# x held as high and low part on the two halves of the array's rows, q and k slices in pairs, transposes by sets, another order of a step

## The chip, the cores and the metric

The kernel runs on the 8 cores of one Trainium2 chip. Each core works on half an image for itself; there is no traffic between cores. The metric is device time in microseconds of the slowest core, given as the median of the runs.

## What is computed

```python
x = x + window_attention(group_norm(x))        # x: 4 x 192 x 192 x 64, fp32

# group_norm: 32 groups over all pixels of an image, no scale or shift
# window_attention: roll by (-4, -4); windows of 64 tokens; 8 heads of 64
q = x_inp @ Wq; k, v = split(x_inp @ Wkv)
sim  = einsum('bhid,bhjd->bhij', q * SCALE, k) + pos_emb
attn = softmax(sim)
out  = einsum('bhij,bhjd->bhid', attn, v)
out  = out @ Wo + bo                            # then rolled back and added to x
```

## The kernel before

A core has 288 windows in 24 **steps** of 12. A step has 3 **slots** of 4 windows: 2 **sets** (the two halves of the core's rows) by 2 windows. Two steps make a **pair**.

The work opens with the statistics of the group norm, which read the whole image in 18 chunks. From then on x of a step is normalised (`normalise`, VectorE), written as a 16-bit high part (`high_part`, ScalarE) and a 16-bit low part, the rest (`low_part`, GpSimd; `first_low_part` on VectorE for the first two steps). The weights have high and low parts too. The three products high by high, low by high and high by low (`PARTS`) make one projection. In `x_hl` set 0 lies on partitions 0 to 63 and set 1 on 64 to 127, high and low parts in different columns.

TensorE's groups of matmuls, by the names used below:

- **V** (`project_v`, L736): v of one slot, 6 matmuls on 64 rows by 128 columns of the array, 512 columns streamed; the two sets use the two halves of the rows at once.
- **QK** (`project_qk`, L747): one 64-wide slice of q or of k of a pair of steps, 12 matmuls on 64 by 64 quarters, 384 columns streamed, four quarters at once.
- **S** (`scores`, L782): q by k of a slot, 64 matmuls on 64 by 64 quarters, 64 columns streamed, fp32.
- **T** (`transposes`, L796): the probabilities of a slot, 8 transposes on the full 128 by 128 array, 128 columns streamed, fp32.
- **O** (`weigh`, L815): probabilities by v, 64 matmuls like those of S.
- **OUT** (`output`, L832): the last projection of a step, 64 matmuls on quarters, 192 columns streamed.

Results go through a **ring** of four pairs of PSUM banks, used strictly in the program's order (`ring_uses`); a use waits until the fourth use ahead of it is read out (`wait_banks`). ScalarE reads out v, q, o, the transposes (`read_pt`) and every fourth slice of k, and makes the exponentials; VectorE reads the other k slices, adds positions to S (`add_positions`, L638), takes maxima, sums and reciprocals and adds the residual (`finish`); GpSimd subtracts the maximum (`below_max`), halves one of the two sums (`half_sums`) and makes the probabilities. SyncE's queue loads x by pairs (`load_x`), turns v between partitions by 8 DMAs a step (`turn_v`), stores the result and loads the residual.

All orders are written out by hand. In loop step n TensorE makes S of the step's three slots, T two slots later, O three slots later, OUT one step later, and in between the projections for later steps in the order of `AHEAD` (`FIRST` for those ahead of the loop). A loop step has three stretches, one a slot, called thirds here.

## Time and profile before

| | us |
|---|---|
| median of 3 runs | 532.09 (528.67 to 548.88) |
| the profiled execution: its time | 534.58 |
| the profiled execution: span of the slowest core (core 2) | 532.8 |
| busy in the span: TensorE, ScalarE, VectorE, GpSimd | 460.4, 406.3, 387.6, 364.7 |
| granted clock of the cores, mean | 0.993 to 1.000 |

The time holds 1.8 us outside of the span. A busy share is a mean over the span: the first 45 us are statistics, in which TensorE has almost nothing to do. Durations of one instruction hold a part that overlaps with the next; so what a group of matmuls costs is read from its start to the start of the next group.

### The profile page before, as it was taken

The page shows a single profiled execution, that of the slowest core. Times are in us where ns is not written, and L with a number is a line of the kernel's source. Part 1 is how long each engine was busy: PE and PEld are TensorE (multiplying, and loading weights), DVE is VectorE, ACT ScalarE, POOL GpSimd, SP SyncE. Part 2 cuts the span into 40 slices and gives each one's busy share as a digit, 9 for nine tenths or more (in the row PEclk, how much of TensorE's full clock was granted, in tenths as well). Part 3 has the DMA queues.
Part 4 walks back from the last instruction along what each step waited for, and adds up shares of the span by engine and source line. Part 5 has one row for each costly group of instructions (what it writes and reads, how often), then busy time and mean ns, then how long its engine had stood idle before and what let it go on. Part 6 is the DMA issues. An engine that isn't in the chain of part 4 may idle for free.

```text
span 532.8 us, 31733 instructions; the slowest of 8 cores (522.6 to 532.8 us)
## 1 busy us (share of the span) xinstructions
PE 460.4 (86%) x14074; PEld 347.8 (65%) x14074; DVE 387.6 (73%) x767; ACT 406.3 (76%) x846; POOL 364.7 (68%) x389
## 2 busy tenths in 40 slices
PE   0008889999999899999999999999999999999885
PEld 0003557768777577677777777776777777767774
DVE  2785697867967677777977877776786787686761
ACT  0206779888898688888988898898887889778653
POOL 0002288778777768768877777877877877677882
PEclk9999999999999899999999999999999999999989
DMA  8994542453354252353443345245334325325510
GB/s 205 327 308 90 149 121 64 122 153 86 100 151 107 78 151 70 115 153 82 122 133 101 99 138 135 85 119 156 81 100 136 101 73 151 94 62 152 134 37 17
DMA packets 40713, 64.70 MB, mean 121 GB/s; under 512 B 5632, under 2 KB 36352, under 8 KB 40576
## 3 DMA queue, kind: packets, MB, share of 16 engines
q1 hardware_dynamic: 40256, 61.88, 41.4%
q8 instruction: 111, 1.82, 1.5%
q10 hardware_dynamic: 320, 0.79, 0.6%
q14 instruction: 26, 0.21, 0.1%
HBM read 20.19 MB, written 4.72 MB: 47 GB/s over the span
## 4 chain that ended last, share of the span: by engine, by line
PE 79%; DMA 5%; issue 5%; POOL 4%; ACT 3%; DVE 2%; POOLq 0%; SPq 0%; ACTq 0%; DVEq 0%
PE ring L747 18%; PE ring L815 14%; PE ring L796 13%; PE ring L782 13%; PE ring L832 12%; PE ring L736 10%; DMA k_sb<-x_ch 5%; POOL e_in L359 2%; DVE stats L574 1%; POOL probs L378 1%; ACT q_sb L455 1%; ACT v_tok L479 1%; POOL e_half L369 1%; PE ring L719 0%; ACT e_sb L501 0%
## 5 line engine op out<-in xcount | busy, mean ns | idle before, releaser
L359 POOL TENSOR_TENSOR e_in<-s_pos,row_max 128x512 f32<-128x512 f32 x144 | 148.4, 1046 | 43.1 <-DVE row_max L647 40.0
L378 POOL TENSOR_TENSOR probs<-e_sb,row_inv 128x512 f32<-128x512 f32 x144 | 147.4, 1046 | 0.8 <-DVE row_inv L665 0.8
L747 PE MATMUL ring<-x_hl,w_qkv 64*64 64x384 f16 x2304 | 120.3, 327 | 8.5 <-issue 6.9
L638 DVE TENSOR_TENSOR s_pos<-ring,pos_up 128x512 f32<-128x512 f32 x144 | 92.4, 683 | 24.0 <-PE ring L782 23.9
L524 ACT ACTIVATE o_sb<-ring 128x512 f32<-128x512 f32 x144 | 79.1, 609 | 39.2 <-PE ring L815 38.5
L479 ACT ACTIVATE v_tok<-ring 128x512 f32<-128x512 f32 x144 | 78.9, 608 | 26.8 <-PE ring L736 21.2
L501 ACT ACTIVATE e_sb<-e_in 128x512 f32<-128x512 f32 x144 | 92.3, 665 | 8.1 <-POOL e_in L359 8.1
L369 POOL TENSOR_TENSOR e_half<-e_sb 128x256 f32<-128x256 f32 x72 | 52.8, 733 | 65.2 <-ACT e_sb L501 65.0
L815 PEld LDWEIGHTS ring<-pt_sb,v_sb 64*64 64x64 f32 x4608 | 76.6, 135 | 29.6 <-issue 28.0
L815 PE MATMUL ring<-pt_sb,v_sb 64*64 64x64 f32 x4608 | 86.4, 221 | 8.7 <-issue 6.9
L647 DVE TENSOR_REDUCE row_max<-s_pos 128x8 f32<-128x512 f32 x144 | 93.2, 675 | 0.0
L623 DVE COPY k_sb<-ring 128x384 f32<-128x384 f32 x144 | 71.2, 550 | 29.8 <-PE ring L747 29.8
L782 PEld LDWEIGHTS ring<-k_sb,q_sb 64*64 64x64 f32 x4608 | 79.2, 136 | 17.2 <-issue 12.3
L747 PEld LDWEIGHTS ring<-x_hl,w_qkv 64*64 64x64 f16 x2304 | 62.3, 107 | 37.6 <-issue 18.1
L782 PE MATMUL ring<-k_sb,q_sb 64*64 64x64 f32 x4608 | 83.4, 221 | 3.0 <-issue 1.7
L455 ACT ACTIVATE q_sb<-ring 128x384 f32<-128x384 f32 x192 | 82.3, 515 | 4.3 <-PE ring L747 4.3
L796 PE MATMUL ring<-ident,probs 128*128 128x128 f32 x576 | 80.4, 283 | 5.4 <-POOL probs L378 4.3
L511 ACT ACTIVATE pt_sb<-ring 128x512 f32<-128x512 f32 x144 | 81.8, 650 | 2.0 <-PE ring L796 2.0
L796 PEld LDWEIGHTS ring<-ident,probs 128*128 128x128 f32 x576 | 62.7, 143 | 26.5 <-issue 19.9
L832 PE MATMUL ring<-o_sb,w_out 64*64 64x192 f32 x1536 | 68.2, 325 | 1.8 <-ACT o_sb L524 1.2
L832 PEld LDWEIGHTS ring<-o_sb,w_out 64*64 64x64 f32 x1536 | 59.0, 133 | 7.6 <-issue 4.7
L678 DVE SCALAR_TENSOR_TENSOR y_sb<-ring,bo_sb,res 128x192 f32<-128x192 f32 x48 | 17.8, 412 | 62.3 <-PE ring L832 62.3
(39 smaller groups left out, 281.8 us busy)
## 6 DMA issues: line engine op xcount, KB each, us to landing
v_sb<-v_tok SPq DMA_DIRECT2D x192, 192.0 KB
k_sb<-x_ch SPq DMA_DIRECT2D x18, 512.0 KB, 8.8
x_in<-x_pairs SPq DMA_DIRECT2D x12, 384.0 KB, 4.0
res<-x_out SPq DMA_DIRECT2D x24, 192.0 KB, 3.5
out<-y_sb SPq DMA_DIRECT2D x24, 192.0 KB, 3.7
k_sb<-wkv ACTq DMA_DIRECT2D x2, 256.0 KB, 10.7
k_sb<-wq ACTq DMA_DIRECT2D x2, 128.0 KB, 8.9
e_in<-pos SPq DMA_DIRECT2D x2, 128.0 KB, 9.0
```

Of the source, the lines that this page charges most:

```text
L359: pool.tensor_tensor(e_in[:, w], s_pos[:, w], row_max[:, w, :, None].broadcast_to([P, HEADS, L]), ALU.subtract).then_inc(sub_made, 1)
L378: pool.tensor_tensor(probs[:, par, :, w, :], e_sb[:, par, w], row_inv[:, par, w, :, None].broadcast_to([P, HEADS, L]), ALU.mult).then_inc( ...
L455: nc.scalar.activation(head_rows(q_sb, pair, st, s), tokens_of(banks_of(use)[st]), ACT.Copy).then_inc(free_of(use), 1)
L479: nc.scalar.activation(v_tok[:, step % 2, :, tile, st, :], banks_of(use)[st][:, :].rearrange("p (s d) -> p s d", d=DH), ACT.Copy, scale=1. ...
L501: nc.scalar.activation(e_sb[:, slot % 2, w], e_in[:, w], ACT.Exp, scale=1.0 / SIM_UP).then_inc(exp_made, 1)
L638: nc.vector.tensor_tensor(s_pos[:, w].rearrange("p h (t s) -> p h t s", s=SLICES), banks_of(use)[w][:, :].rearrange("p (h s t) -> p h t s" ...
L647: nc.vector.reduce_max(row_max[:, w], s_pos[:, w], AX.X).then_inc(max_made, 1)
L747: last = mm(banks_of(use)[st][w * DH:(w + 1) * DH, 0:PAIR_TOK], w_qkv[r, w_part, col:col + DH], x_hl[r, pair % 2, x_part].rearrange("p (a ...
L782: last = mm(banks_of(use)[w][st * L:(st + 1) * L, h * L:(h + 1) * L], q_sb[r, pair % 2, st, tile, h, :], k_sb[r, pair % 2, st, tile, h, :] ...
L796: last = nc.tensor.transpose(banks_of(use)[half][:, h * P:(h + 1) * P], probs[:, slot % 2, half * HALF + h].rearrange("p w j -> p (w j)"), ...
L815: last = mm(banks_of(use)[w][st * DH:(st + 1) * DH, h * L:(h + 1) * L], v_sb[r, step % 2, h, tile, st, :], pt_sb[r, h, st * L:(st + 1) * L ...
L832: last = mm(banks_of(use)[st][w * C:(w + 1) * C, 0:SET_TOK], w_out[r, s, :], o_sb[r, s, w].rearrange("p a h t -> p (a h t)"), start=s == 0 ...
```

## The change

- **x stacked.** `x_in` holds one step for both sets, with the same 64 channels on both halves of the partitions: x is loaded twice (two DMAs of 192 KB a step in place of one of 384 KB a pair; `x_steps` for `x_pairs`), two steps deep as against two pairs. `normalise` and `high_part` work on 768 columns a step in place of 384. The low part takes the place of one copy: VectorE makes that of set 0 on partitions 64 to 127, GpSimd that of set 1 on 0 to 63, 384 columns each. PE waits for both (`x_made` is two semaphores).
- **V**: 2 matmuls on all 128 rows (high and low at once, by the high weights), then 2 on 64 rows (high by the low weights), in place of 6.
- **QK**: 4 matmuls on 128 rows by 64 columns, then 4 on quarters, in place of 12. In the loop two uses of the ring go together, the stacked matmuls of both first; the bank of the second is waited for ahead of the quarters of the first.
- **T**: 16 transposes of 64 rows (one set) by 128 columns with 64 columns streamed, each set to its bank, in place of 8 on the full array. One fill of the ring in place of two, so both `read_pt` and O wait for all of it.
- **Order of a step**: TensorE starts a step with S; ScalarE reads v tiles 0 and 1, k slices 0, 1, 2 and q slices 2, 3; VectorE reads q slices 0, 1, k slice 3 and v tile 2. Semaphores of the softmax are split by window. `FIRST` keeps its order, without pairs.

The diff's core:

```diff
-AHEAD = (("v", 0), ("v", 1), ("q", 0), ("k", 0), ("v", 2), ("q", 1), ("k", 1), ("k", 2), ("q", 2), ("q", 3), ("k", 3))
+AHEAD = (("v", 0), ("q", 0), ("k", 0), ("v", 1), ("q", 1), ("k", 1), ("k", 2), ("q", 2), ("v", 2), ("k", 3), ("q", 3))
...
-                for i, (x_part, w_part) in enumerate(PARTS):
+                for st in range(SETS):
+                    mm(banks_of(use)[st][:, :], x_hl[:, (step // 2) % 2, st, at:at + P],
+                       w_qkv[:, 0, 2 * INNER:3 * INNER], start=True, stop=False)
+                for st in range(SETS):
+                    r = slice(st * C, (st + 1) * C)
+                    last = mm(banks_of(use)[st][:, :], x_hl[r, (step // 2) % 2, st, at:at + P],
+                              w_qkv[r, 1, 2 * INNER:3 * INNER], start=False, stop=True)
...
+                for use in uses:
+                    wait_banks(pe, use)
+                    for st in range(SETS):
+                        for w in range(WIN):
+                            mm(banks_of(use)[st][w * DH:(w + 1) * DH, 0:PAIR_TOK], weights(slice(0, P), 0, use),
+                               window(slice(0, P), use, st, w), start=True, stop=False)
+                for use in uses:
                     for st, w in CORNERS:
                         r = slice(st * C, (st + 1) * C)
+                        last = mm(banks_of(use)[st][w * DH:(w + 1) * DH, 0:PAIR_TOK], weights(r, 1, use),
+                                  window(r, use, st, w), start=False, stop=True)
+                    last.then_inc(ring_filled, 1)
...
-                for half in range(2):
-                    for h in range(HALF):
-                        last = nc.tensor.transpose(banks_of(use)[half][:, h * P:(h + 1) * P],
-                                                   probs[:, slot % 2, half * HALF + h].rearrange("p w j -> p (w j)"),
-                                                   ident[:, :])
-                    last.then_inc(ring_filled, 1)
+                for h in range(HEADS):
+                    for st in range(SETS):
+                        r = slice(st * L, (st + 1) * L)
+                        last = nc.tensor.transpose(banks_of(use)[st][:, h * L:(h + 1) * L],
+                                                   probs[r, slot % 2, h].rearrange("p w j -> p (w j)"), ident[r, r])
+                last.then_inc(ring_filled, 1)
...
+                scores(slot)
                 project(part(step, 0))
-                scores(slot)
-                project(part(step, 1))
+                project(part(step, 1), part(step, 2))
                 weigh(slot - 3)
-                project(part(step, 2))
                 transposes(slot - 2)
+                scores(slot + 1)
                 project(part(step, 3))
-                scores(slot + 1)
-                project(part(step, 4))
+                project(part(step, 4), part(step, 5))
                 weigh(slot - 2)
-                project(part(step, 5))
                 transposes(slot - 1)
-                project(part(step, 6))
-                project(part(step, 7))
+                project(part(step, 6), part(step, 7))
                 scores(slot + 2)
+                project(part(step, 8))
                 weigh(slot - 1)
-                project(part(step, 8))
-                project(part(step, 9))
-                project(part(step, 10))
+                project(part(step, 9), part(step, 10))
                 transposes(slot)
                 output(step - 1)
```

TensorE, at the passage from the last slices of a step through the transposes of its first slot. Before (L747 is QK, L796 T, L832 OUT; `ring_0` and `ring_1` are the two banks of a pair, `x4` counts equal rows):

```order
L747 MATMUL ring_0<-x_hl,w_qkv 64x384
L747 MATMUL ring_1<-x_hl,w_qkv 64x384
L796 MATMUL ring_0<-ident,probs 128x128 x4
L796 MATMUL ring_1<-ident,probs 128x128 x4
L832 MATMUL ring_0<-o_sb,w_out 64x192
L832 MATMUL ring_1<-o_sb,w_out 64x192
```

Now, from the last two transposes of the second third on (L844 is T, L780 the stacked matmuls of two uses of QK, L785 their quarters):

```order
L844 MATMUL ring_0<-ident,probs 128x64
L844 MATMUL ring_1<-ident,probs 128x64
L780 MATMUL ring_0<-x_hl,w_qkv 64x384 x2
L780 MATMUL ring_1<-x_hl,w_qkv 64x384 x2
L780 MATMUL ring_0<-x_hl,w_qkv 64x384 x2
L780 MATMUL ring_1<-x_hl,w_qkv 64x384 x2
L785 MATMUL ring_0<-x_hl,w_qkv 64x384
L785 MATMUL ring_1<-x_hl,w_qkv 64x384
```

A transpose writes 64 columns and alternates between the banks; a use of QK has two forms of matmul one behind the other, where it had one.

VectorE, the first third of a loop step and the beginning of the second. Before (L598 `normalise`, L638 `add_positions`, L647 `maxima`, L659 `sums`, L665 `inverses`, L623 `read_k`):

```order
L598 TENSOR_SCALAR x_in<-x_in,gn_tab 128x384
L638 TENSOR_TENSOR s_pos<-ring_0,pos_up 128x512
L638 TENSOR_TENSOR s_pos<-ring_1,pos_up 128x512
L647 TENSOR_REDUCE row_max<-s_pos 128x8
L659 TENSOR_REDUCE row_sum<-e_sb 128x8
L647 TENSOR_REDUCE row_max<-s_pos 128x8
L659 TENSOR_REDUCE row_sum<-e_half 128x8
L665 RECIPROCAL row_inv<-row_sum 128x16
L623 COPY k_sb<-ring_0 128x48x8
L623 COPY k_sb<-ring_1 128x48x8
```

Now the first third (L655 `add_positions`, L665 `maxima`, L613 `read_q`, L677 `sums`, L684 `inverses`):

```order
L655 TENSOR_TENSOR s_pos<-ring_1,pos_up 128x512
L655 TENSOR_TENSOR s_pos<-ring_0,pos_up 128x512
L665 TENSOR_REDUCE row_max<-s_pos 128x8
L613 COPY q_sb<-ring_0 128x48x8
L613 COPY q_sb<-ring_1 128x48x8
L665 TENSOR_REDUCE row_max<-s_pos 128x8
L677 TENSOR_REDUCE row_sum<-e_half 128x8
L677 TENSOR_REDUCE row_sum<-e_sb 128x8
L684 RECIPROCAL row_inv<-row_sum 128x16
```

A slice is now read between the two maxima; `normalise` has moved to the second third.

## Rows read from the trace of the kernel before

**Rows 1.** The page: busy time by engine, and the chain that ended last.

```profile
PE 460.4 (86%) x14074; PEld 347.8 (65%) x14074; DVE 387.6 (73%) x767; ACT 406.3 (76%) x846; POOL 364.7 (68%) x389
...
PE 79%; DMA 5%; issue 5%; POOL 4%; ACT 3%; DVE 2%; POOLq 0%; SPq 0%; ACTq 0%; DVEq 0%
```

**Rows 2.** Timeline, TensorE, four beginnings of OUT: start us, us, matmuls.

```profile
90.63 1.19 PE L832 MATMUL ring<-o_sb,w_out 64*64 64x192 f32 x22
...
306.58 0.72 PE L832 MATMUL ring<-o_sb,w_out 64*64 64x192 f32 x12
...
325.06 1.21 PE L832 MATMUL ring<-o_sb,w_out 64*64 64x192 f32 x24
...
481.12 1.16 PE L832 MATMUL ring<-o_sb,w_out 64*64 64x192 f32 x19
```

**Rows 3.** Busy us (instructions) of PE, PEld, DVE, ACT, POOL over those 20 steps.

```profile
90.63:481.12 390.49, 376.64 (x11720) 286.58 (x11721) 298.72 (x599) 331.71 (x699) 301.95 (x319) 1.00 0.41 113
```

**Rows 4.** Waits of TensorE from 62 to 486 us: total us, times, longest.

```profile
PE ring L747 <- issue: 6.9, 7, 2.5
```

**Rows 5.** Timeline, TensorE, one loop step: start us, us to the last end.

```profile
270.88 1.16 PE L782 MATMUL ring<-k_sb,q_sb 64*64 64x64 f32 x64
271.98 0.82 PE L736 MATMUL ring<-w_qkv,x_hl 64*128 64x512 f16 x6
...
273.71 0.67 PE L747 MATMUL ring<-x_hl,w_qkv 64*64 64x384 f16 x12
274.31 1.09 PE L796 MATMUL ring<-ident,probs 128*128 128x128 f32 x8
275.33 0.68 PE L747 MATMUL ring<-x_hl,w_qkv 64*64 64x384 f16 x12
275.84 1.10 PE L782 MATMUL ring<-k_sb,q_sb 64*64 64x64 f32 x64
276.87 0.82 PE L736 MATMUL ring<-w_qkv,x_hl 64*128 64x512 f16 x6
...
280.92 1.17 PE L747 MATMUL ring<-x_hl,w_qkv 64*64 64x384 f16 x24
281.92 1.10 PE L782 MATMUL ring<-k_sb,q_sb 64*64 64x64 f32 x64
282.85 1.16 PE L815 MATMUL ring<-pt_sb,v_sb 64*64 64x64 f32 x61
```

**Rows 6.** One line's instructions: ns min/median/max, first and last start us.

```profile
L796 PEld LDWEIGHTS ring<-ident,probs x576: 137/141/230, 72.3 to 523.7; 128*128 128x128 f32 x192
...
L782 PEld LDWEIGHTS ring<-k_sb,q_sb x4608: 129/135/228, 59.7 to 511.4; 64*64 64x64 f32 x192
...
L815 PE MATMUL ring<-pt_sb,v_sb x4608: 212/218/311, 76.3 to 525.4; 64*64 64x64 f32 x192
```

**Rows 7.** Groups by form on VectorE: busy us, mean ns, idle before.

```profile
L638 DVE TENSOR_TENSOR s_pos<-ring,pos_up 128x512 f32<-128x512 f32 x144 | 92.4, 683 | 24.0 <-PE ring L782 23.9
...
L598 DVE TENSOR_SCALAR x_in<-x_in,gn_tab 128x384 f32<-128x384 f32 x24 | 12.4, 523 | 0.0
...
L604 DVE TENSOR_TENSOR x_hl<-x_in,x_hl 128x384 f16<-128x384 f32 x2 | 1.0, 555 | 0.2 <-ACT x_hl L438 0.2
```

**Rows 8.** Timelines of VectorE, TensorE and SyncE's queue, ahead of the loop.

```profile
43.67 0.87 DVE L598 TENSOR_SCALAR x_in<-x_in,gn_tab 128x384 f32<-128x384 f32 x2
44.74 1.03 DVE L604 TENSOR_TENSOR x_hl<-x_in,x_hl 128x384 f16<-128x384 f32 x2 [0.20 <-ACT x_hl L438]
...
45.52 2.63 PE L736 MATMUL ring<-w_qkv,x_hl 64*128 64x512 f16 x12
...
59.73 1.16 PE L782 MATMUL ring<-k_sb,q_sb 64*64 64x64 f32 x64 [0.96 <-ACT k_sb L467]
...
51.87 7.35 SPq L307 DMA_DIRECT2D v_sb<-v_tok  x8
```

**Rows 9.** Timeline, TensorE, the last transposes; in brackets the idle time before.

```profile
523.02 1.09 PE L796 MATMUL ring<-ident,probs 128*128 128x128 f32 x8 [0.96 <-POOL probs L378]
```

More of the change, by code:

```diff
@@ L130, in build @@
     RESBUF = 2
[L132 removed]
+    use_of = ring_uses(STEPS)
     ctx = ExitStack()
@@ L236, in free_of, with wait_filled @@
             return ring_free[use_of[use] % PAIRS]
-        def wait_filled(eng, use, but=0):
-            wait(eng, ring_filled, fills_of[use] - but)
+        def wait_filled(eng, *uses):
+            wait(eng, ring_filled, max(use_of[use] for use in uses) + 1)
         def wait_banks(eng, use):
@@ L286, in _, with load_x @@
         def _(sp):
-            def load_x(pair):
-                sp.dma_start(x_in[:, pair % XBUF], x_pairs[pair]).then_inc(x_loaded[pair % XBUF], 16)
+            def load_x(step):
+                if step >= STEPS:
+                    return
+                for made in x_made:
+                    wait(sp, made, step - XBUF + 1)
+                for copy in range(2):
+                    sp.dma_start(x_in[copy * C:(copy + 1) * C, step % XBUF].rearrange("p a n -> p (a n)"),
+                                 x_steps[step]).then_inc(x_loaded[step % XBUF], 16)
             def load_residual(step):
@@ L298, in turn_v @@
             def turn_v(step):
-                wait_read(sp, ("v", step, TILES - 1))
+                for tile in range(TILES):
+                    wait_read(sp, ("v", step, tile))
                 if step >= 2:
@@ L762, in project @@
+                    last.then_inc(ring_filled, 1)
+            def project(*uses):
+                if uses[0] is None:
+                    return
+                if uses[0][0] == "v":
+                    use, = uses
+                    _, step, tile = use
+                    if tile == 0:
+                        for made in x_made:
+                            wait(pe, made, step + 1)
+                    wait_banks(pe, use)
                     project_v(use)
                 else:
-                    project_qk(use)
+                    if any(s == 0 for _, _, s in uses):
+                        for made in x_made:
+                            wait(pe, made, 2 * uses[0][1] + 2)
+                    project_qk(uses)
```

370 lines of the change are left out of this document (183 added, 187 removed).

## The prediction

> **What bounds the kernel now.** First the page: the chain that ended last runs 79% over TensorE, no other engine has over 4% of it, and 5% is "issue" [rows 1]. Then the timeline of TensorE, by the beginnings of OUT, of which there is one a step: 20 steps from 90.63 to 481.12 us, so 19.52 us a step, and 18.48 in a short one (306.58 to 325.06) [rows 2]. Over the same 20 steps TensorE is busy 18.83 us a step, ScalarE 16.59, GpSimd 15.10, VectorE 14.94 [rows 3]. So a step lasts as long as TensorE's groups, and the 1.04 us between the mean and the short step are waits. The list of TensorE's waits has most of them under "issue", 7 of them with 6.9 us and up to 2.5 us at once for QK alone [rows 4]: stops with no other engine behind them. The change leaves the count of instructions about as it is (per step 586 matmuls before; 572 now), so I leave these waits as they are. What is worth something is the sum of TensorE's groups in a step, from start to start.
>
> **The prices** are all in one step's timeline [rows 5]. S with quarters before and behind it: 281.92 to 282.85, 0.93 us for 16 rounds of four matmuls, 0.058 a round. S that is followed by V: 275.84 to 276.87, 1.03; so leaving one form of the array for another costs 0.10. S between two V: 270.88 to 271.98, 1.10; entering S costs 0.07 more. Two QK behind T: 280.92 to 281.92, 0.50 a use, three rounds of 0.16 and next to nothing for entering (one QK from T to S, 275.33 to 275.84, has 0.51); QK followed by T: 273.71 to 274.31, 0.60, again 0.10 for leaving. T: 274.31 to 275.33, 1.02; less 0.10 for leaving and some 0.05 for entering, eight transposes of 0.109 each.
>
> **The stacked products** save no streaming. QK before: 12 matmuls, four at once, three rounds. Now 4 matmuls take all rows and half the columns, two at once, which is two rounds, and the quarters one: three again. V before: three rounds of two. Now two matmuls on the whole array one after the other, and one round of two: three. I take 0. That two stacked ones run side by side on the two halves of the columns no row shows, but four quarters do, and two of them share the same rows; if they didn't, 2 rounds of 0.16 on 8 uses a step would be 2.6 us a step, the far end.
>
> **The transposes** go from 8 with 128 columns streamed to 8 rounds of two with 64. S's round is fp32 with 64 columns too: 0.058. So 8 x (0.109 - 0.058) = 0.41 us a slot, 1.22 a step. What could hold a round longer is the loading of weights, now two loads of 128 columns a round. A load for T is recorded with 141 ns, one of 64 fp32 columns for S with 135 [rows 6], and S gets four of those into each 0.058 round. So the round by S; the other end is today's 0.109, no gain.
>
> **Changes of form.** Before, a step has 12: three times into V and out of it, three times into T and out. The new order has again 12 of that kind (V to QK and T to S among them), and 8 more at which the columns stay and only the rows change: three inside V (all rows, then half), four inside the QK groups, and one from O to the stacked QK of the last third. Price: 0.10 for leaving, 0.01 for entering, since all of these but one enter V or QK: 0.11, so 0.88 a step. No row shows a change of the rows alone; every change of today's also changes the columns. The ends are 0 and 0.17 (0.10 with S's 0.07).
> The Trainium skill says in TensorEngine Tiling (Array Packing), section Tiling Modes, Key Properties, that a change of the tiling mode drains TensorE, while a change of the tile in one mode does not. For changes of the columns the trace agrees (0.10), for rows alone no row here shows it. By the rule the extra 0.88 stands; without it a step is 0.88 shorter, which is the first rival.
>
> **A step on TensorE** thus changes by -1.22 + 0.88 = -0.34 us, 20 steps by -6.8 us. In the steps behind 481 us there is no QK, and T waits for GpSimd (0.96 us before the last T [rows 9]); a shorter T only waits longer. I count nothing there, nor in the first step.
>
> **The other engines.** VectorE takes on a second copy in `normalise` (two of 384 columns last 0.87 together, so 0.44 more [rows 8]), the low part (0.50, 1.0 us for two [rows 7]) and two reads of V of the size of an addition of positions (92.4 us over 144, 0.64 each [rows 7]): 2.2 us more, 17.1 a step. ScalarE loses two reads and gains one copy; GpSimd keeps its work. TensorE's step of 18.48 - 0.34 = 18.1 plus 1.0 of waits still covers VectorE; if the cover is gone, see below. The tightest place I find is the last third: S ends, VectorE does two additions and two reads of V, 4 x 0.64 = 2.6 us, and only then has T the bank of V; TensorE meanwhile has V, O and a QK pair, with changes of form 0.85 + 1.07 + 1.2 = 3.1 us. So 0.5 us are left.
>
> **Queues.** SyncE now waits for the low part of step n + 3 ahead of `turn_v` for step n + 1. That low part stands at the end of the loop step before, and `turn_v` has to wait for v tile 2 in the last third anyway: nothing. Ahead of the loop it does count: `load_x(4)` waits for the low part of step 2, which ScalarE makes ready only behind q slice 5, and `turn_v(0)` is behind it. Today it begins at 51.87 and lasts 7.35 us [rows 8]; some 10 us later it would be done by 70, while the first O is at 76.3 [rows 6]. Hidden; from 7 us more on, each would count.
>
> **Ahead of the loop.** Today `normalise` begins at 43.67, the first V at 45.52, the first S at 59.73, after 0.96 us of waiting for the last k [rows 8]. Twice the columns in `normalise` and `high_part` and the low part of GpSimd put the first V 0.9 us later. The 16 single uses of QK have two changes of rows each, 16 x 2 x 0.11 = 3.5, the V 0.3. Part of this lies in waits for readers that are there today. Ends 0.9 and 4.7; I take 2.8, the middle.
>
> **Sum:** -6.8 + 2.8 = -4.0 us. The profiled execution took 534.58 (span 532.8 and 1.8 around it), so 530.6; the median of the runs, 532.09, is 2.5 lower: 528 us.
>
> **Rivals.**
> First, a change of rows alone is free. For it: no row shows one, and loads for the other half of the rows could go ahead. Then a step gains the full 1.22 and the opening costs 0.9: -24.4 + 0.9, 508.6 us; half free, 518.
> Second, slower: the loads of weights set T's round. For it: each round loads 128 columns twice. Against it: 141 ns beside 135 for half the columns. If the round stays 0.109, T gains nothing, and 20 x 0.88 + 2.8 = +20.4 gives 552 us; from a round of 0.09 on it is over 2%.
> The Trainium skill says in TensorE: Matmul & The Clock Gate, LDWEIGHTS (loading the stationary operand), that a load lasts by its columns and not by its rows, at 1.2 columns a ns; as an estimate from that page 107 ns for 128 columns, so T would not gain. The rows speak against that rate, as 128 columns are recorded only 6 ns longer than 64 [rows 6].
> Third, VectorE becomes the bound. For it: 17.1 of 18.1 us, and reads of q, k and v now stand between its maxima, on which GpSimd waits. It waits 24.0 us for S today [rows 7], 1.0 a step; with that it has 18.1 too, and any further wait is TensorE's. At 0.6 us a step: +12, 540 us. Over 2% from 0.75 a step on.
> Fourth, stacked matmuls do not run side by side: +2.6 a step, 580 us.
>
> **How the numbers follow.** The forecast 0.37, its own range 520 to 536; rows free or partly free 0.30; loads bound 0.14; VectorE 0.17; not side by side 0.02. A measurement of this kernel can tell about 2% from no change, so faster is below 521.4 and slower above 542.7. Faster: 0.04 of the forecast, 0.29 of the first rival: 0.33. Slower: 0.13 of the second, 0.06 of the third, 0.02 of the fourth: 0.21. Within 2%: 0.46. The range from 506 to 549 leaves out some 0.05 below, and above 0.09 of the second rival and the fourth.
>
> **What would show it.** T from its start to the next group 0.61 us; if it is near 1.0, the second rival. V 0.85 and a QK pair 1.1 to 1.2; if V stays at 0.75 and the pair at 1.0, rows are free. A QK pair of 1.6 would be the fourth. The beginnings of OUT 18.1 apart in short steps and 19.2 in the mean; if the groups have these prices and the steps are longer, TensorE's waits name VectorE or its readers. The first V at 46.4, the first S at 62.5. I would be wrong altogether if the stops under "issue" grow or go away, since they are 1 us a step and I let them stand.

## The result and the profile after

| | before | after |
|---|---|---|
| median of 4 runs, us | 531.19 (528.67 to 548.88) | 543.17 (542.04 to 544.25) |
| the profiled execution, us | 534.58 | 543.31 |

The ratio is 1.0241, 95% interval 1.0193 to 1.0290: the changed kernel is slower by about 12 us; whether by more than 2% the interval leaves open. The forecast was 528.0 with a range from 506 to 549: the result lies within the range, but on the other side of no change. Some executions are slower at a lower granted clock on part of the cores (on the chip of experiments 1 to 3 nearly all, there mostly on cores 4 to 7); ratios leave them out, as here the 548.88, and the traces of experiments 1 and 2 are read on one of the cores 0 to 3.

The page of the changed kernel, busy time by engine, the queue that brings instructions, and the chain that ended last:

```profile
PE 458.3 (85%) x13738; PEld 327.2 (60%) x13738; DVE 448.7 (83%) x835; ACT 396.9 (73%) x800; POOL 383.0 (71%) x391
...
q8 instruction: 108, 1.77, 1.4%
...
PE 77%; issue 7%; DMA 5%; DVE 5%; POOL 3%; ACT 1%; SPq 0%; ACTq 0%; DVEq 0%; POOLq 0%
```

In the chain TensorE has 77% where [rows 1] has 79, "issue" 7 instead of 5 and VectorE 5 instead of 2.

The timeline of TensorE on the slowest core (start, us to the last end, count): the first OUT, one short loop step from its OUT to the next, the 21st OUT, and the last.

```profile
95.01 1.69 PE L878 MATMUL ring<-o_sb,w_out 64*64 64x192 f32 x36
...
193.93 2.83 PE L878 MATMUL ring<-o_sb,w_out 64*64 64x192 f32 x64
196.58 1.11 PE L828 MATMUL ring<-k_sb,q_sb 64*64 64x64 f32 x64
197.62 0.60 PE L756 MATMUL ring<-w_qkv,x_hl 128*128 128x512 f16 x2
198.16 0.39 PE L760 MATMUL ring<-w_qkv,x_hl 64*128 64x512 f16 x2
198.48 0.84 PE L780 MATMUL ring<-x_hl,w_qkv 128*64 128x384 f16 x8
199.25 0.52 PE L785 MATMUL ring<-x_hl,w_qkv 64*64 64x384 f16 x8
199.60 1.10 PE L861 MATMUL ring<-pt_sb,v_sb 64*64 64x64 f32 x64
200.63 0.71 PE L844 MATMUL ring<-ident,probs 64*128 64x64 f32 x16
201.28 1.16 PE L828 MATMUL ring<-k_sb,q_sb 64*64 64x64 f32 x64
...
211.99 0.54 PE L878 MATMUL ring<-o_sb,w_out 64*64 64x192 f32 x5
...
487.30 1.52 PE L878 MATMUL ring<-o_sb,w_out 64*64 64x192 f32 x31
...
533.48 4.85 PE L878 MATMUL ring<-o_sb,w_out 64*64 64x192 f32 x64 [1.18 <-ACT o_sb L512]
```

From start to start: V (L756, L760) 197.62 to 198.48, 0.86 (expected 0.85); a pair of QK (L780, L785) 198.48 to 199.60, 1.12 (1.1 to 1.2); T (L844) 200.63 to 201.28, 0.65 (0.61); the short step 193.93 to 211.99, 18.06 (18.1). Every price came out to within 0.04 us. But the 20 steps took 392.29 us, 19.61 each, where 19.2 was expected. The busy time of these steps, the answer to [rows 3] (columns PE, PEld, DVE, ACT, POOL, then the granted clock), and TensorE's waits over 62 to 486 us, the answer to [rows 4]:

```profile
95.01:487.30 392.29, 372.58 (x11445) 270.54 (x11441) 350.89 (x658) 323.11 (x661) 317.27 (x320) 1.00 0.44 122
```

```profile
PE ring L828 <- issue: 12.4, 18, 1.7
PE ring L861 <- issue: 3.1, 7, 0.9
PE ring L780 <- issue: 3.0, 3, 1.9
```

The same view of before has, beside the QK row of [rows 4], 6.1 us in O and 1.7 in S: 14.7 in these three. Now it is 18.5, mostly in S.

Set against the sum, by the slowest core of each trace:

| stretch | before | after | difference | predicted |
|---|---|---|---|---|
| to the first OUT | 90.63 | 95.01 | +4.4 | +2.8 |
| 20 steps | 390.49 | 392.29 | +1.8 | -6.8 |
| from there to the end | 51.7 | 54.2 | +2.5 | 0 |

All three are worse than predicted; the middle by 8.6 us, more than the other two together. These are the slowest cores. In the mean over the eight cores the differences are +5.3, -1.3 and +3.3: the steps gained a little, 5.5 us less than predicted, and the two ends together cost about as much more. 20 steps at their short step would be 369.6 before and 361.2 after. So on these cores the time above the short step rose from 20.9 to 31.1 us, by 10.2, and that took the gain of 8.4 and more. The experiments are about this time first, then about the two ends.

### The profile page after: what moved, and what is told of

It is laid out like the page before. It is cut to its first block, busy times and chain, and to the rows that moved or that the text cites. A ratio compares the mean times of both kernels' runs of the same rounds, so it can differ in the third digit from the quotient of the medians.

```text
span 541.5 us, 31361 instructions; the slowest of 8 cores (528.7 to 541.5 us)
## 1 busy us (share of the span) xinstructions
PE 458.3 (85%) x13738; PEld 327.2 (60%) x13738; DVE 448.7 (83%) x835; ACT 396.9 (73%) x800; POOL 383.0 (71%) x391
## 4 chain that ended last, share of the span: by engine, by line
PE 77%; issue 7%; DMA 5%; DVE 5%; POOL 3%; ACT 1%; SPq 0%; ACTq 0%; DVEq 0%; POOLq 0%
PE ring L780 13%; PE ring L861 13%; PE ring L828 12%; PE ring L878 12%; PE ring L844 8%; PE ring L785 8%; PE ring L756 7%; DMA k_sb<-x_ch 5%; PE ring L760 4%; POOL probs L372 1%; DVE stats L564 1%; POOL e_in L353 1%; DVE s_pos L655 1%; DVE row_max L665 1%; POOL e_half L363 0%
## 5 line engine op out<-in xcount | busy, mean ns | idle before, releaser
L353 POOL TENSOR_TENSOR e_in<-s_pos,row_max 128x512 f32<-128x512 f32 x144 | 157.4, 1094 | 72.4 <-DVE row_max L665 65.8
L372 POOL TENSOR_TENSOR probs<-e_sb,row_inv 128x512 f32<-128x512 f32 x144 | 153.4, 1085 | 5.2 <-DVE row_inv L684 4.9
L655 DVE TENSOR_TENSOR s_pos<-ring,pos_up 128x512 f32<-128x512 f32 x144 | 92.5, 683 | 35.7 <-PE ring L828 34.5
L491 ACT ACTIVATE e_sb<-e_in 128x512 f32<-128x512 f32 x144 | 87.5, 656 | 19.7 <-POOL e_in L353 19.4
L665 DVE TENSOR_REDUCE row_max<-s_pos 128x8 f32<-128x512 f32 x144 | 97.5, 679 | 1.7
L861 PE MATMUL ring<-pt_sb,v_sb 64*64 64x64 f32 x4608 | 84.8, 220 | 7.6 <-issue 3.8
L861 PEld LDWEIGHTS ring<-pt_sb,v_sb 64*64 64x64 f32 x4608 | 79.5, 135 | 17.3 <-issue 12.9
L780 PE MATMUL ring<-x_hl,w_qkv 128*64 128x384 f16 x768 | 83.7, 333 | 4.4 <-issue 3.0
L467 ACT ACTIVATE v_tok<-ring 128x512 f32<-128x512 f32 x98 | 53.3, 599 | 39.1 <-PE ring L760 26.5
L447 ACT ACTIVATE k_sb<-ring 128x384 f32<-128x384 f32 x136 | 60.5, 509 | 7.2 <-PE ring L785 3.8
L381 POOL TENSOR_TENSOR x_hl<-x_in,x_hl 64x384 f16<-64x384 f32 x24 | 22.5, 940 | 60.1 <-ACT x_hl L433 59.9
L844 PE MATMUL ring<-ident,probs 64*128 64x64 f32 x1152 | 51.2, 228 | 6.2 <-issue 5.2
L785 PE MATMUL ring<-x_hl,w_qkv 64*64 64x384 f16 x768 | 52.2, 338 | 0.5 <-issue 0.5
L780 PEld LDWEIGHTS ring<-x_hl,w_qkv 128*64 128x64 f16 x768 | 34.7, 109 | 29.0 <-issue 15.9
L844 PEld LDWEIGHTS ring<-ident,probs 64*128 64x128 f32 x1152 | 41.5, 138 | 16.6 <-issue 13.5
```

Of the source, the lines that this page charges most:

```text
L353: pool.tensor_tensor(e_in[:, w], s_pos[:, w], row_max[:, w, :, None].broadcast_to([P, HEADS, L]), ALU.subtract).then_inc(sub_made[w], 1)
L372: pool.tensor_tensor(probs[:, par, :, w, :], e_sb[:, par, w], row_inv[:, par, w, :, None].broadcast_to([P, HEADS, L]), ALU.mult).then_inc( ...
L491: nc.scalar.activation(e_sb[:, slot % 2, w], e_in[:, w], ACT.Exp, scale=1.0 / SIM_UP).then_inc(exp_made[w], 1)
L655: nc.vector.tensor_tensor(s_pos[:, w].rearrange("p h (t s) -> p h t s", s=SLICES), banks_of(use)[w][:, :].rearrange("p (h s t) -> p h t s" ...
L665: nc.vector.reduce_max(row_max[:, w], s_pos[:, w], AX.X).then_inc(max_made[w], 1)
L780: mm(banks_of(use)[st][w * DH:(w + 1) * DH, 0:PAIR_TOK], weights(slice(0, P), 0, use), window(slice(0, P), use, st, w), start=True, stop=F ...
```

## The experiments

Times are medians; a ratio is to the kernel before on the same chip. In each row of busy time the first column is the stretch of 20 steps from OUT to OUT, PE's count over 20 the matmuls of a step.

**1. T by sets alone, on the kernel before.**

```diff
-                for half in range(2):
-                    for h in range(HALF):
-                        last = nc.tensor.transpose(banks_of(use)[half][:, h * P:(h + 1) * P], ...)
-                    last.then_inc(ring_filled, 1)
+                for h in range(HEADS):
+                    for st in range(SETS):
+                        r = slice(st * L, (st + 1) * L)
+                        last = nc.tensor.transpose(banks_of(use)[st][:, h * L:(h + 1) * L], ...[r], ident[r, r])
+                last.then_inc(ring_filled, 1)
```

> The kernel before with one part of the change alone: the transposes T by sets on half the rows (16 a slot instead of 8 on the full array, one fill of the ring instead of two, O waits for both read_pt). Theory A (the groups' prices are as predicted and PE's own time sets the step; what was lost lies in stops inside groups, in the opening and in the end): T becomes 0.64 us from its start to the next group instead of 1.03, so a short step falls from 18.48 to about 17.3 us; of the 24 us that 20 steps would give, some 4 to 8 come back as stops in O and S, and 1 to 2 us in the last slots, where O now waits for all of T: 508 to 520 us. Rival B (the readers and VectorE set the step in either order, so PE's groups may shrink as they like): 526 to 533 us. Rival C (T by sets is itself the loss): 535 us or more.

Measured: 542.0 us beside 539.2 for before. Core 3, its steps and its longest waits (L813 is O, L746 QK, L796 T here):

```profile
89.80:484.39 394.59, 361.31 (x12200) 275.60 (x12201) 299.21 (x599) 331.95 (x699) 301.32 (x319) 1.00 0.39 112
```

```profile
PE ring L813 <- issue: 13.3, 16, 1.7
PE ring L746 <- issue: 5.9, 9, 1.6
PE ring L830 <- ACT q_sb L455: 5.4, 12, 0.5
PE ring L796 <- issue: 4.3, 6, 1.3
```

TensorE is busy 15 us less than in [rows 3], and the steps take 4 us more. All that T gave was taken by waits, most of them stops that name no other engine: the steps less their busy time, 33.3 us here, are 13.9 in [rows 3]. Theory A had 4 to 8 us for this growth, and it is 19. The median span of cores 0 to 3 is 531 to 535 us in the four runs, beside 525 to 528 in six of seven runs of before. So the time lies on the side of rival C: in the order of before T by sets alone is a loss, though by the stops and not by a longer T.

**2. T on the full array again, on the changed kernel**; the diff is the first one backwards, with the fills by halves.

> The changed kernel with one part undone: T on the full array again, by halves of the heads, in two fills, O starting on the first half. Theory A: T costs 1.22 us a step more, 24 us over 20 steps, and gives back part of it, since a long T with few instructions now stands between O and S (stops inside groups fall from 14 to 22 us to about 10) and the last slots are less serial (1 to 2 us): 550 to 562 us. Rival B (readers set the step): 541 to 546 us. Rival C (T by sets is the loss): below 537 us.

Measured: 552.3 us in the median and 542.0 in the fastest of six runs; the median span of cores 0 to 3 is 536 to 538 us in every run. Core 2:

```profile
96.28:485.14 388.86, 386.61 (x10961) 283.11 (x10961) 351.97 (x658) 326.13 (x660) 317.24 (x320) 1.00 0.46 122
```

TensorE is busy 386.61 of 388.86 us; "issue" is down to 2.1 us. The step is 19.44 us in the mean and 19.19 in a short one, 1.14 more than in the changed kernel, which is T's price for three slots (3 x 0.38). T by sets is worth that 1.14 in a short step and nothing in the mean. The 542.0 is the time of rival B, but not for its reason: TensorE waits for no reader in these steps.

**3. What a stop is.** Behind the last product of the changed kernel stand 512 matmuls of 64 columns and 512 of 256, without a wait:

```diff
+            for width in (1, 4):
+                for _ in range(8):
+                    for h in range(0, HEADS, 1):
+                        for w, st in CORNERS:
+                            ...
+                            mm(banks[w][st * L:(st + 1) * L, h0 * L:(h0 + width) * L], q_sb[r, 1, st, 0, h, :], ...)
```

> The changed kernel, and behind its last product two stretches without any wait, whose results nobody reads: eight rounds of the 32 matmuls of S with 64 columns, then eight rounds of the same number with 256 columns. Theory A (PE's code comes in blocks of 256 recorded instructions, and one block takes about 2.4 us to come): the narrow stretch, which is 8 rounds of 1.03 us without stops, shows a stop at every 254 or so recorded instructions, so that each such block takes 2.4 to 2.6 us instead of about 2.05; the wide stretch shows none over 0.1 us. Rival (the stops inside groups come from banks, semaphores or memory traffic of the other engines): no stop at a fixed distance in either stretch, as the other engines stand still by then.

Timeline of TensorE of this kernel on core 4 (granted clock 1.00 in this stretch), and its instruction queue; ScalarE, VectorE and GpSimd have ended by the second row:

```profile
543.97 2.86 PE L915 MATMUL ring<-k_sb,q_sb 64*64 64x64 f32 x178 [0.96 <-DVE y_sb L697]
548.04 2.09 PE L915 MATMUL ring<-k_sb,q_sb 64*64 64x64 f32 x128 [1.21 <-issue]
552.06 2.09 PE L915 MATMUL ring<-k_sb,q_sb 64*64 64x64 f32 x128 [1.93 <-issue]
555.80 33.94 PE L915 MATMUL ring<-k_sb,q_sb 64*64 64x64 f32 x590 [1.65 <-issue]
```

```profile
q8 instruction: 116, 1.90, 1.5%
```

Between two stops stand exactly 128 matmuls, with their 128 loads of weights 256 instructions. TensorE runs them in 2.09 us and then stands still for 1.65 and 1.93: a block takes 4.02 and 3.74 us from stop to stop (2.4 to 2.6 were expected). On the eight cores together such a block takes 3.47 to 4.02 us, 3.73 in the mean of 16. The last 78 narrow and all 512 wide matmuls run without one. The queue's packets fit: 1.90 MB in 116 packets is 16.4 KB each, 64 bytes for each of 256 instructions; the changed kernel has 27,476 matmuls and loads, and 108 packets, 254 for a packet. So TensorE's code comes in blocks of 256 instructions, and one that it runs through faster than these 3.5 to 4.0 us ends in a stop.
The Trainium skill says in Advanced Engine Details and Errata, section ISA Cache, that a line of an engine's instruction cache is 16 KB, 256 instructions. The 128 matmuls and their loads agree with the size; the 3.74 and 4.02 us are this run's.

The loop shows the same distance. When TensorE's matmuls and loads are counted through in the trace of the changed kernel, all 30 of its stops over 0.15 us in the 20 steps lie at the same place in a block of 256, give or take one instruction, and they hold 19.6 of the 19.7 us in which TensorE is not busy there. In the kernel before these are 15 stops and 13.2 of 13.9 us. From start to start, which also counts what the recorded durations overlap, the matmuls at these places come 27.5 us later in all than the same matmuls in the median of the 20 steps, and 18.3 in the kernel before: 9.2 us more, which is most of the 10.2 by which the time above the short step grew.

That changes how a step is read. 586 matmuls with their loads are 4.6 blocks, as an estimate at 3.73 us 17.1 us a step; 572 are 4.5 and 16.7; 610 are 4.8 and 17.8; 548 are 4.3 and 16.0. The short steps have 18.48 us before and 18.06 now, so in the mean of a step the code comes only just in time. What follows, that blocks with S and O in them, which run in 2 to 3 us, lose time that blocks with OUT, V or QK don't give back, is inferred.

**4. Half the code in S and O.** In both kernels one matmul of 128 columns takes two heads, with the first head's weights: the same columns stream, and S and O compute something else for every second head. The edit for O is alike.

```diff
-                for h in range(HEADS):
+                for h in range(0, HEADS, 2):
...
-                        last = mm(banks_of(use)[w][st * L:(st + 1) * L, h * L:(h + 1) * L],
-                                  q_sb[r, pair % 2, st, tile, h, :], k_sb[r, pair % 2, st, tile, h, :],
+                        last = mm(banks_of(use)[w][st * L:(st + 1) * L, h * L:(h + 2) * L],
+                                  q_sb[r, pair % 2, st, tile, h, :], k_sb[r, pair % 2, st, tile, h:h + 2, :],
```

> The changed kernel with S and O in half as many matmuls: one matmul of 128 columns takes two heads with the first head's weights, so the columns that stream stay as they are and S and O compute something else for every second head. PE has 96 matmuls a step fewer on record for S and as many fewer for O (380 instead of 572). Theory A (PE's instructions come in blocks of 256, a block takes about 4 us to come, and 572 matmuls with their weight loads are 4.5 blocks a step, which is 18 us): with 3 blocks a step the stops inside groups vanish, and 20 steps run at the sum of their groups, 17.5 to 18.2 us, or at VectorE's 17.1 where that is more: 512 to 524 us. Rival (the steps are long because the readers in their new order hold PE up, and the stops are only where that shows): 536 to 545 us, with waits for ScalarE, VectorE or GpSimd in the place of the stops.

> The same edit on the kernel before: S and O in half as many matmuls of 128 columns (every second head computes something else), 394 matmuls a step instead of 586. Theory A: without stops the steps run at the sum of their groups, 18.3 to 18.6 us instead of 19.4, so 20 steps are 16 to 22 us shorter: 510 to 517 us; and the difference to the changed kernel with the same edit shows what the change would be worth in a step if the code came in time (predicted: 0.34 us a step, 7 us in all, less what the opening and the end take back). Rival: 526 to 533 us.

Measured: the changed kernel 507.3 us, ratio 0.9545 [0.9486, 0.9604]; the kernel before 505.3 us, 0.9517 [0.9458, 0.9576]. The steps, first of the changed kernel, then of before:

```profile
96.97:452.30 355.33, 355.25 (x7604) 242.90 (x7600) 346.75 (x658) 319.28 (x661) 315.76 (x320) 1.00 0.48 133
```

```profile
90.10:454.12 364.02, 363.89 (x7881) 266.86 (x7881) 297.42 (x598) 329.79 (x699) 301.58 (x319) 1.00 0.42 120
```

TensorE is busy for the whole of both stretches, and no stop is left. The steps are 17.77 and 18.20 us: 0.43 apart, the difference that the short steps of the two kernels have as well (0.34 was predicted). So the sum of the groups was right, and it is what a step lasts once the code is in time: 8.7 us over 20 steps. Both kernels came out faster than expected, since S and O got 0.05 us shorter each, which I had not counted. But even here the changed kernel is 2.1 us slower in all: its first OUT comes at 96.97 instead of 90.10, and this with the end takes back the 8.7.

**5. T by sets and half the code, on the kernel before**, the diffs of 1 and 4 together.

> The kernel before with T by sets, and S and O in half as many matmuls of 128 columns (every second head computes something else), 418 matmuls a step. With all its matmuls T by sets gave the kernel before nothing (its stops rose from about 13 to 25 to 30 us in 20 steps). Theory A: with the code in time T by sets gives its 1.2 us a step: 17.2 to 17.6 us a step, or VectorE's 17.1 with a little more, so 15 to 25 us less than the kernel before with the same edit: 490 to 502 us. Rival B (VectorE at 17.1 us and the readers bound the step by themselves): no more than 8 us less than the kernel before with the same edit, with waits of PE for VectorE and GpSimd on record.

Measured: 508.3 us, ratio 0.9573 [0.9504, 0.9642]. Its steps and TensorE's waits (L830 is OUT, L746 QK):

```profile
87.03:451.47 364.44, 349.82 (x8361) 256.99 (x8361) 296.05 (x599) 329.99 (x699) 301.39 (x319) 1.00 0.44 120
```

```profile
PE ring L830 <- ACT q_sb L455: 9.7, 21, 0.5
PE ring L746 <- ACT o_sb L523: 3.7, 18, 0.2
```

TensorE is busy 14 us less than in the run above, and the steps are no shorter. Rival B has the time right and the engine wrong: it is ScalarE's reading of the banks that OUT and QK now wait for. In the order of before a shorter T is worth nothing even with the code in time. With as many matmuls, T by sets and the new order the steps take 17.73 us (the second run of experiment 6) instead of 18.22; that run differs in more than the order, so that the order alone is not shown.

**6. Products on rows of their own, not stacked**, on the changed kernel, with its S and O and then with half their code:

```diff
-                    mm(banks_of(use)[st][:, :], x_hl[:, (step // 2) % 2, st, at:at + P],
-                       w_qkv[:, 0, 2 * INNER:3 * INNER], start=True, stop=False)
+                    mm(banks_of(use)[st][:, :], x_hl[r, (step // 2) % 2, st, at:at + P],
+                       w_qkv[r, 0, 2 * INNER:3 * INNER], start=True, stop=False)
+                for st in range(SETS):
+                    r = slice(st * C, (st + 1) * C)
+                    mm(banks_of(use)[st][:, :], x_lo[r, (step // 2) % 2, at:at + P],
+                       w_qkv[r, 0, 2 * INNER:3 * INNER], start=False, stop=False)
```

> The changed kernel with one part undone: the products of x are no longer stacked. x is still loaded twice, and VectorE and GpSimd make the low parts in the same halves, but each low part goes to rows of its own set in a tensor of its own, and every product is on 64 rows (three rounds for V and for each slice of q and k, as before). Order, T by sets and pairs of slices stay. Theory A (blocks of code): the groups lose the eight changes from the full array to half its rows, 0.88 us a step (a short step of about 17.2 us), but a step has 610 matmuls on record instead of 572, 4.8 blocks of 256 instructions instead of 4.5, so that the stops grow by about 1.2 us a step: 540 to 549 us. If only the sum of the groups counted: 525 to 530 us. If the changes of rows are free: no short step under 18 us.

> The changed kernel with the products of x on 64 rows (not stacked) and with S and O in half as many matmuls of 128 columns (every second head computes something else): 418 matmuls a step. With every matmul of S and O the products on 64 rows made the steps longer (19.7 us instead of 19.3). Theory A (blocks of code come too late; with few enough of them the sum of the groups counts): 0.88 us a step less than the changed kernel with the same edit of S and O, which ran at 17.77 us; so 16.9 us, or VectorE's 17.1 and a little more: 17.1 to 17.4 us a step and 493 to 500 us. If the changes of rows are hidden or cheaper than counted: 17.6 to 17.8 us a step, 505 to 508 us.

Measured: 550.0 us, ratio 1.0360 [1.0288, 1.0431], and 503.5 us, 0.9495 [0.9426, 0.9565]. The steps of the first and its longest wait (L844 is S here), then the steps of the second and its waits for VectorE (L877 is O):

```profile
92.35:493.61 401.26, 361.70 (x12205) 281.35 (x12201) 354.64 (x658) 323.23 (x661) 316.31 (x320) 1.00 0.45 119
```

```profile
PE ring L844 <- issue: 20.5, 22, 1.9
```

```profile
93.16:447.83 354.67, 347.32 (x8361) 253.04 (x8361) 345.95 (x658) 318.87 (x661) 315.81 (x320) 1.00 0.48 133
```

```profile
POOL e_in L356 <- DVE row_max L669: 28.4, 62, 1.6
...
PE ring L877 <- DVE s_pos L659: 6.0, 18, 0.3
```

With the code of 610 matmuls TensorE is busy 10.9 us less than in the changed kernel and the steps take 9 us more: theory A. With half the code of S and O its busy time falls by 7.9 us and the steps hardly, 17.73 instead of 17.77: VectorE, busy 17.3 of 17.7 us, and GpSimd behind it are the next bound. The shortest steps of the first run, 17.9 to 18.5 us by core, would also fit changes of rows that cost nothing, since hardly one is free of stops. Only the last of the 20 steps of the second run shows the price, as VectorE has no low part to make in it any more: 16.97 us, where the changed kernel with half the code has 17.71, so 0.74 for the eight extra changes.

Ahead of the loop it shows as well. Two single uses of QK in the changed kernel's timeline:

```profile
53.26 0.52 PE L780 MATMUL ring<-x_hl,w_qkv 128*64 128x384 f16 x4
...
53.99 0.52 PE L780 MATMUL ring<-x_hl,w_qkv 128*64 128x384 f16 x4
```

They begin 0.73 us apart, where [rows 5] has 0.50 for one: 0.23 for two changes of rows, 0.12 each (0.11 was taken). Without them the stretch from the first V to the first S is 13.4 us (mean of eight cores, half the code in S and O) instead of 17.0.

**7. The slices ahead of the loop in pairs**, on the changed kernel.

```diff
-            for use in FIRST:
-                project(use)
+            singles = list(FIRST)
+            while singles:
+                count = 1 if singles[0][0] == "v" else 2
+                project(*singles[:count])
+                del singles[:count]
```

> The changed kernel with the first pair's slices of q and k, ahead of the loop, also in pairs (full-array products of both, then those on half the rows), so that eight of the sixteen changes from the full array to half the rows and back fall away. Theory: from the first V to the first S the changed kernel takes 16.4 us over the cores instead of 14.0, since each change costs about 0.11 us each way; this falls by 0.9 to 1.8 us, and the time by about 1 us, 541 to 543 us. If readers set that stretch: unchanged.

Measured: 540.3 us, ratio 1.0167 [1.0069, 1.0264]. A pair takes 1.22 us there instead of twice 0.73, 2 us less over eight. The stretch from V to S shrank by 0.6 us only, 16.4 to 15.8 in the mean, for S waits longer for the last k (1.58 us on one core, 1.04 in the changed kernel's slowest, the row below). So most of it went to the readers.

```profile
63.16 1.16 PE L828 MATMUL ring<-k_sb,q_sb 64*64 64x64 f32 x64 [1.04 <-ACT k_sb L447]
```

**8. The clock at the end**, on the changed kernel: five products of 512 columns ahead of each O of the last three slots, eight ahead of the last OUT.

```diff
+                if slot >= SLOTS - 3:
+                    busy_work(use, 5)
                 wait_read(pe, ("t", slot))
```

> The changed kernel, and in the last three slots PE does products that nobody reads while it waits for pt_sb (five of 512 columns ahead of each O) and for o_sb (eight ahead of the last OUT). Theory: in the changed kernel the stretch from the 21st OUT to the end is 3.3 us longer than before (53.9 against 50.6 us over the cores), mostly since PE stands still longer between T, O and OUT, then runs at half its clock and does the last OUT in 4.5 to 5.2 us instead of 2.83. With the clock kept the last OUT takes 2.83 us on every core, the stretch is 51 to 52 us, and the kernel 540 to 542 us. If the longer waits themselves are the cost: the stretch stays at 53 us or more and the time within 1 us of the changed kernel.

Measured: 539.6 us, ratio 1.0185 [1.0093, 1.0277]. Its last OUT on the slowest core:

```profile
532.69 2.83 PE L887 MATMUL ring<-o_sb,w_out 64*64 64x192 f32 x64
```

It is 2.83 us on all eight cores, as in the kernel before. In the changed kernel's slowest core it lasts 4.85, behind the 1.18 us in which TensorE waits for o_sb, and the granted clock of that stretch (the value behind the busy times) is 0.58, which is mostly 1.2 of the two levels 1.2 and 2.4 GHz:

```profile
533.40:538.40 5.00, 4.85 (x64) 3.56 (x64) 0.00 (x0) 0.02 (x1) 0.00 (x0) 0.58 0.00 0
```

The stretch from the 21st OUT to the end shrank from 54.1 to 52.8 us in the mean over the cores, so 2.0 of the 3.3 us more than before remain. O's waits for `pt_sb` in the last 42 us are a part of it, 2.5 us now (L861 is O) and 1.4 before (L815):

```profile
PE ring L861 <- ACT pt_sb L501: 2.5, 2, 1.3
```

```profile
PE ring L815 <- ACT pt_sb L511: 1.4, 3, 0.7
```

Experiment 2, which undoes T by sets and its one fill of the ring alone, has this stretch at 50.8 us in the mean, as before, and the last OUT at 2.83 on seven of eight cores. So the loss at the end comes with T by sets. The medians of the changed kernel and this one differ by 3.6 us, but on two chips, so that not all of it can be put down to this.

**9. Other orders**, to part the number of instructions from their order. First O ahead of the slices in two slots, then V between O and T in two slots, in three, and the latter with 7 and 8. For the second:

```diff
                 scores(slot)
-                project(part(step, 0))
                 project(part(step, 1), part(step, 2))
                 weigh(slot - 3)
+                project(part(step, 0))
                 transposes(slot - 2)
```

> The changed kernel with another order in two of the three slots: S, V, O, slices of q and k, T instead of S, V, slices of q and k, O, T (the ring and ScalarE's order of reading follow), so that O, T and the next S no longer stand next to each other. The number of matmuls stays. Theory A1 (the stops come from the number of instructions in a step, 4.5 blocks of about 4 us each, wherever they stand): stops of 14 to 22 us in 20 steps stay, and the time is within 1 per cent of the changed kernel, 538 to 548 us. Theory A2 (they come from O, T and S standing together): stops fall under 8 us, 528 to 535 us.

> The changed kernel with another order in two of the three slots: S, slices of q and k, O, V, T instead of S, V, slices of q and k, O, T (the ring and ScalarE's order of reading follow). V stands between O and T, so O, T and the next S are no longer together, and T follows V's products on half the rows without a change of form (five changes a slot instead of six, about 0.1 us each). Theory A (stops are taken where few matmuls stand near many; a form change costs 0.1 us): a short step of 17.8 to 17.9 us instead of 18.05, stops of 4 to 11 us in 20 steps instead of 14 to 22, a mean step of 18.3 to 18.7 us, 525 to 533 us. Rival (the number of instructions alone decides, or a reader that comes later takes the place of the stop, as with O ahead of the slices): a mean step of 19.1 to 19.4 us, 538 to 544 us.

> The same order in all three slots: the last slot runs S, slices of q and k, O, V, T instead of S, V, O, slices of q and k, T (VectorE's and ScalarE's order of reading follows). Two more changes of form fall away, 0.2 us a step. Theory A: a short step of about 17.65 us, a mean step 0.1 to 0.3 us below that of the same order in two slots, and 3 to 6 us less in time. Rival (readers): no better, or up to 5 us longer, with waits of PE for VectorE or ScalarE in the last slot.

> The order S, slices of q and k, O, V, T in all three slots, with the slices ahead of the loop in pairs, and products that nobody reads while PE waits in the last three slots. From the two runs that had one of these alone: 1 us less by the pairs and 2 to 3 us less at the end than with the order alone; so 520 to 530 us if the order does what theory A says of it, 534 to 540 us if it does nothing.

Measured: 541.3 us, ratio 1.0197 [1.0093, 1.0301]; 543.1, 1.0237 [1.0203, 1.0272]; 583.4, 1.0977 [1.0928, 1.1027]; 580.0, 1.0922 [1.0898, 1.0946]. The steps with O ahead on the slowest core, and those with V between O and T:

```profile
95.62:483.67 388.05, 376.92 (x11445) 264.00 (x11441) 350.78 (x659) 322.20 (x661) 316.18 (x320) 1.00 0.46 123
```

```profile
98.39:486.89 388.50, 370.18 (x11445) 269.77 (x11441) 350.42 (x658) 320.43 (x661) 317.51 (x320) 1.00 0.46 123
```

With O ahead the stops of TensorE fell to half (8.7 us of "issue" in these steps), and 4.3 us of it came back as busy time, which two more changes of form a step would explain (as an estimate 20 x 2 x 0.11 = 4.4); the short step is 18.70. Order does matter, beside the number, but the steps became only 0.2 us shorter on this core, 0.1 in the mean over the eight, and the time is that of the changed kernel. With V between O and T, T waits for VectorE's read of q (3.4 us on this core), "issue" still has 11.9 us, and the short step is about 18.6 instead of 18.06. Neither cause is shown alone; the times are those of A1 in the first and of the rival in the second.

The order in three slots failed at VectorE, for which TensorE waits there (L782 is QK). Its low part, in the changed kernel and in that one:

```profile
PE ring L782 <- DVE x_hl L602: 14.3, 8, 2.0
```

```profile
L600 DVE TENSOR_TENSOR x_hl<-x_in,x_hl 64x384 f16<-64x384 f32 x24 | 30.5, 1271 | 2.5 <-ACT x_hl L433 1.9
```

```profile
L602 DVE TENSOR_TENSOR x_hl<-x_in,x_hl 64x384 f16<-64x384 f32 x24 | 65.2, 2718 | 2.5 <-ACT x_hl L435 1.9
```

The same instruction lasts 1.27 us in the one and 2.72 in the other, where 0.50 had been counted for it. No version that computes everything beats the kernel before.

## Why the prediction was wrong

- **"I leave these waits as they are" is the step that failed.** It rested on the count of instructions being about the same, 586 and 572, as if the stops were a fixed toll. They are what is left when blocks of 256 instructions are run through faster than the next one comes (experiment 3), so the faster a group gets at the same count, the more of it turns into a stop. T by sets does both wrong: 0.38 us less for a slot, and 16 matmuls instead of 8. The 8.4 us that the groups gave in 20 steps went there on the slowest core, and 1.8 more; in the mean over the cores 7.1 of them. That they stay with the code in time is shown by experiment 4. It is the sign that the prediction itself gave for being wrong altogether: the idle time of TensorE in the steps grew from 13.9 to 19.7 us.
- **The sum of the groups was right**: T 0.65, V 0.86, QK 1.12, the short step 18.06 for 18.1, and 0.43 us a step between the two kernels with half the code for 0.34. Stacked products run side by side, T's loads of weights do not set its round, and a change of rows alone costs 0.09 (0.74 for eight) to 0.12. The first, second and fourth rival are out.
- **VectorE as the bound**, the third rival: it is busy 17.5 us a step (17.1 predicted), since its low part lasts 1.27 us. In the 20 steps of the changed kernel TensorE does not stop for it; with the code in time it is the next bound, at 17.7 (experiment 6), and it broke the order in three slots.
- **"I count nothing" behind 481 us** failed by 2.5 us on the slowest core and 3.3 in the mean. O now waits for both halves of `pt_sb`, TensorE stands still longer in the last slots, the granted clock falls to 0.58, and the last OUT takes 4.85 us instead of 2.83. Experiment 8 gave the clock back, and with T undone in experiment 2 the loss is gone.
- **Ahead of the loop** the first V came at 46.45 (46.4), the first S at 63.16 (62.5), and the first OUT 4.4 us later instead of 2.8: within its ends of 0.9 to 4.7, except that "nothing in the first step" cost another 1 us (from S to OUT 31.85 instead of 30.90). In the mean over the cores the first OUT is 5.3 us later, outside of these ends: 3.6 to the first S and 1.7 from there. The turning of V ended at 72 us and was hidden.

## What to carry to other kernels

Count the instructions of the engine that bounds the kernel and hold them against the rate at which blocks of them come, here 256 in 3.5 to 4.0 us, before a shorter group is booked as a gain; "issue" waits inside a group, at an even distance in instructions, are that limit. Then halving the instructions of two groups at the same columns can be worth more (26 us on the kernel before) than making a group shorter. And price the ends apart: an opening and a last step run once, but a loss there is not shared with any wait.

## What was not expected of the hardware

- A block of 256 instructions of TensorE takes 3.47 to 4.02 us from stop to stop, with no other engine at work. A stretch of S alone would want one every 2.09 us.
- VectorE is held up by GpSimd in a subtraction that reads two tensors in SBUF. In the opening VectorE's first low part and its second, with GpSimd's two beside it:

```profile
44.99 0.56 DVE L600 TENSOR_TENSOR x_hl<-x_in,x_hl 64x384 f16<-64x384 f32 x1 [0.32 <-ACT x_hl L433]
45.04 2.14 POOL L381 TENSOR_TENSOR x_hl<-x_in,x_hl 64x384 f16<-64x384 f32 x2 [43.58 <-ACT x_hl L433]
...
45.72 1.88 DVE L600 TENSOR_TENSOR x_hl<-x_in,x_hl 64x384 f16<-64x384 f32 x1 [0.18 <-ACT x_hl L433]
...
46.45 1.01 PE L756 MATMUL ring<-w_qkv,x_hl 128*128 128x512 f16 x2 [1.14 <-POOL x_hl L381]
```

The first begins 0.05 us ahead of GpSimd's and takes 0.56 us. The second begins while GpSimd is at work, takes 1.88 and ends 0.42 us after it. In the order with V last in all slots one such instruction lasted 3.60 us:

```profile
375.75 3.60 DVE L602 TENSOR_TENSOR x_hl<-x_in,x_hl 64x384 f16<-64x384 f32 x1
375.90 1.04 POOL L355 TENSOR_TENSOR e_in<-s_pos,row_max 128x512 f32<-128x512 f32 x1
376.90 2.04 POOL L374 TENSOR_TENSOR probs<-e_sb,row_inv 128x512 f32<-128x512 f32 x2
```

The Trainium skill says in SBUF — State Buffer, section Who interferes with whom, that a VectorE instruction with two inputs in SBUF contends with a GpSimd instruction that reads SBUF. The rows agree: 0.56 us where VectorE began first, 1.88 and 3.60 where it worked beside GpSimd's.
